# Two cross-attention layers in one kernel: layer-0 scores over 128 zero-padded rows, and matmul steps moved between score matmuls

**Profile.** The page is one execution under the profiler, slowest core; times in us unless marked ns, Lnnn a source line. Parts: engine busy times, 40 slices in busy tenths (PEclk is TensorE's granted clock), DMA queues, the critical chain, the costliest instruction groups (busy, mean ns, idle before and its releaser), DMA issues.

```text
span 1278.9 us, 31973 instructions
## 1 busy us (share of the span) xinstructions
PE 1198.4 (94%) x9896; PEld 926.6 (72%) x9896; DVE 799.2 (62%) x2385; ACT 748.8 (59%) x2163; POOL 258.7 (20%) x280
## 2 busy tenths in 40 slices
PE   4899999999999999999999999999999999999976
PEld 4667786777778777777777777777777777777754
DVE  3365667666576666756666575766757576675634
ACT  3274646747475674747567574756747475674733
POOL 2222213121121311112121111312121131211200
PEclk9899999999999999999999999999999999999986
DMA  7664626447362744735274473526447363653500
GB/s 230 183 167 91 160 69 157 102 101 179 78 167 61 158 109 97 183 78 160 64 155 117 97 183 73 160 69 143 129 86 193 69 158 77 134 138 85 143 1 7
DMA packets 77821, 153.77 MB, mean 120 GB/s; under 512 B 10384, under 2 KB 47056, under 8 KB 77152
## 3 DMA queue, kind: packets, MB, share of 16 engines
q1 hardware_dynamic: 77792, 153.40, 49.5%
HBM read 113.72 MB, written 39.65 MB: 120 GB/s over the span
## 4 chain that ended last, share of the span: by engine, by line
PE 78%; issue 9%; ACT 5%; DVE 4%; DMA 2%; DVEq 0%; POOL 0%; ACTq 0%; SPq 0%; POOLq 0%
PE PJ L354 21%; PE TP L405 14%; PE SCO L391 8%; PE OA L425 5%; PE PJ L457 5%; PE SCO L634 5%; PE PJ L367 4%; PE SCO L449 4%; PE SCO L395 3%; ACT PR L980 3%; PE SCO L354 2%; DVE SCO L762 2%; PE OA L430 1%; PE SCO L621 1%; ACT PT L993 1%
## 5 line engine op out<-in xcount | busy, mean ns | idle before, releaser
L980 ACT ACTIVATE PR<-SCO,MN 100x361 f32<-100x361 f32 x768 | 425.3, 564 | 209.6 <-DVE MN L762 209.5
L762 DVE CUSTOM_DVE_ANT_0 SCO<-SCO,MK 100x361 f32<-100x361 f32 x768 | 398.7, 552 | 170.5 <-PE SCO L391 137.1
L405 PE MATMUL TP<-ident,PR 100*128 100x100 f32 x2304 | 270.1, 254 | 8.5 <-ACT PT L993 6.1
L405 PEld LDWEIGHTS TP<-ident,PR 100*128 100x128 f32 x2304 | 234.5, 143 | 59.0 <-issue 12.3
L993 ACT ACTIVATE PT<-TP 121x600 f32<-121x600 f32 x256 | 172.3, 673 | 51.1 <-PE TP L405 50.8
L980 ACT ACTIVATION_READ_ACCUMULATOR PR<-SCO,MN 100x1 f32 x768 | 156.7, 204 | 0.0
L774 DVE COPY PT<-TP 121x600 f32<-121x600 f32 x128 | 100.2, 783 | 74.9 <-PE TP L405 73.7
L391 PE MATMUL SCO<-K0S,Q0S 64*100 64x362 f32 x512 | 128.6, 407 | 7.3 <-ACT PR L980 6.3
L395 PE MATMUL SCO<-K1S,Q1S 128*100 128x362 f32 x256 | 94.2, 403 | 27.9 <-ACT PR L980 23.4
L762 DVE DVE_READ_ACCUMULATOR2_ANT MN<- 100x1 f32 x768 | 109.0, 142 | 0.0
L354 PE MATMUL PJ<-TH,WK1h 128*128 128x364 f32 x256 | 92.2, 360 | 1.2 <-DVE WK1l L836 0.9
(11 more groups left out here) (138 smaller groups left out, 1821.6 us busy)
## 6 DMA issues: line engine op xcount, KB each, us to landing
K1S<-k_scr SPq DMA_DIRECT2D x128, 364.0 KB, 6.0
k_scr<-K1HL SPq DMA_DIRECT2D x64, 364.0 KB, 2.5
Q0S<-q_scr SPq DMA_DIRECT2D x128, 100.0 KB, 4.0
K0S<-k_scr SPq DMA_DIRECT2D x64, 182.0 KB, 4.9
AT<-ctx_cols SPq DMA_DIRECT2D x16, 722.0 KB, 9.3
V<-ctx_rows SPq DMA_DIRECT2D x16, 484.0 KB
q_scr<-QHL SPq DMA_DIRECT2D x16, 400.0 KB, 2.5
k_scr<-KHL SPq DMA_DIRECT2D x32, 182.0 KB, 3.0
```

Source lines behind the costliest of these rows:

```text
L405: last = pe.transpose(TP[:, k % 2, c * T:(c + 1) * T], PR[0:T, k % NPR, c * SP:c * SP + P], ident[0:T, 0:T])
L762: dve.tensor_tensor_reduce(out=bank, in0=bank, in1=mask[0:T, :], scale=scale, scalar=3.4e38, op0=ALU.add, op1=ALU.min, accum_out=MN[0:T, k ...
L980: act.activation(PR[0:T, k % NPR, 0:S], SCO[0:T, k % 3, 0:S], ACT.Exp, bias=MN[0:T, k:k + 1], scale=-1.0, accum_out=SM[0:T, k:k + 1]).then ...
```

**Timings so far.**

| what | before |
|---|---|
| median of 3 runs (lowest to highest) | 1279.66 us (1279.44 to 1281.32) |
| the profiled execution: its own time, span | 1280.66 us, 1278.9 us |
| TensorE matmul (PE) busy | 1198.4 us, 94% |
| VectorE, ScalarE busy | 799.2 us (62%), 748.8 us (59%) |
| chain that ended last, by engine | PE 78%, issue 9%, ScalarE 5%, VectorE 4%, DMA 2% |
| interval from one key step to the next, from one layer-1 value step to the next, full clock | 0.16 us, 0.24 us |
| first score; PE busy and granted clock, 0 to 60 us | 56.4 us; 38.8 us; 1.00, 1.00, 0.86, 0.50, 0.96, 1.00 in the six stretches of 10 us |
| wait of the score matmul at 61.41 us | 3.37 us |
| PE busy and granted clock, last batch, 1227 to 1246 us | 12.73 us; 0.81 |
| the same, 1246 to 1262 us (its layer-1 pairs) | 13.23 us; 0.50 |
| the same, 1262 to 1279 us (tail) | 9.89 us; 0.88 |
| six transposes in the last batch, half clock, full clock | 1.23 us, 0.68 us |
| final output product, last batch; the same in two calls in the loop | 5.22 us; 1.97 us each |

**Task.**

```python
# layer 0: 32 query heads, 8 key/value heads, head size 16
q, k, v = x @ Wq + bq, c @ Wk + bk, c @ Wv + bv
attn = softmax(q k^T / 4 + mask)                  # 32 x 100 x 361
y = layernorm(attn v @ Wo + bo + x) * gamma + beta
# layer 1: 16 heads, head size 32
a = layernorm(c) * ln_gamma + ln_beta
attn = softmax((y Wq1^T)(a Wk1^T)^T / sqrt(32))   # 16 x 100 x 361
out = y + tanh(gate) * ((attn (a Wv1^T)) @ Wo1^T)
```

**Modification.** Layer-0 scores now contract over all 128 partitions. The query tile Q0S has two versions, one for each half, and the other half of each is zero. In layer 1, the key steps of the next batch stand between the two scores of a pair and not behind both, and the copies of transposed probabilities stand between the pair's two exponentials (ScalarE) or two mask operations (VectorE). In batch 0 the first scores are issued as soon as layer 0 has its operands; the centring of the layer-1 value weights, and all 48 key steps, come between the pairs. In the last batch, where there is no next batch to project for, `repeated_keys` makes projections into a PSUM bank that nothing reads. To make room, several tiles now share memory (the layer-0 key halves with K1HL, V0T with K1F, the transposed x with Y, the raw key weights with WO0), with waits for that.

```diff
-        KHL = sb("KHL", [P, 2, SW], F32R)
-        V0T = sb("V0T", [P, SC * SP])
+        KHL = K1HL[:, 1, :, :]
+        V0T = K1F[:, 0:SC * SP]
-        XT = sb("XT", [P, C, T])
+        XT = Y[:, 0:C * T].rearrange("p (c t) -> p c t", c=C)
-        Q0S = sb("Q0S", [P, 4, GR, T], F32R)
+        Q0S = sb("Q0S", [P, 2, 4, GR, T], F32R)
-        WK1_raw = PT_flat[:, 0:C * D].rearrange("p (c n) -> p c n", c=C)
+        WK1_raw = WO0
...
+        FIRST_K1_STEPS = spans({2: 7, 3: 7, 4: 7, 5: 7, 6: 7, 7: 7, 8: 6})
+        FIRST_V1_STEPS = spans({9: 6, 10: 6, 11: 6, 12: 6, 13: 6, 14: 4, 15: 2})
...
-                    pe.matmul(dst, Q0S[64 * G:64 * G + 64, j, 2 * gh + gl, :], K0S[64 * G:64 * G + 64, j, 0:SE],
+                    pe.matmul(dst, Q0S[:, G, j, 2 * gh + gl, :], K0S[:, j, 0:SE],
                               start=True, stop=True).then_inc(scored, 1)
...
+            def repeated_keys(n):
+
+                for i in range(n):
+                    pe.matmul(PJ[:, 1, 0:SW], WK1h[:, i % C, 0:P], TH[:, i % C, :], start=True, stop=True)
...
-            pe.wait_ge(k1w_l, 1)
-            for i in range(K1_AHEAD):
-                if i == 3 * C:
-                    pe.wait_ge(q0_l, 4)
-                elif i == 6 * C:
-                    pe.wait_ge(k1_f, 1)
-                keys1(0, i)
...
+                    if first:
+                        first_keys1_steps(p)
+                    else:
+                        keys1_steps(b, p)
                     values1_steps(b, first, p)
+                    if first and p == 0:
+                        values1_bias()
+                    elif first and p == 1:
+                        pe.wait_ge(q0_l, 4)
+                        values1_means()
...
+                else:
+                    pe.wait_ge(v1_ev, 3 * b + 2)
+                    repeated_keys(4)
                 transpose_probs(b, 14)
                 if more:
                     queries0(range(4, 10))
+                else:
+                    repeated_keys(6)
...
+                else:
+                    repeated_keys(18)
                 for c in range(C):
                     if c % 2 == 0:
                         pe.wait_ge(y_ok, 2 * b + c // 2 + 1)
...
-                    for k in (2 * p, 2 * p + 1):
-                        if k >= 35:
-                            pe.wait_ge(prob, NH * b + k - 2)
-                        score(b, k)
+                    if p > 17:
+                        pe.wait_ge(prob, NH * b + 2 * p - 2)
+                    score(b, 2 * p)
+                    if more and p in K1_EARLY:
+                        for i in range(*K1_EARLY[p]):
+                            if i == 3 * C:
+                                pe.wait_ge(v0_ev, b + 2)
+                            elif i == 6 * C:
+                                pe.wait_ge(k1_f, 4 * b + 5)
+                            keys1(b + 1, i)
+                    elif not more:
+                        repeated_keys(3)
+                    if p > 16:
+                        pe.wait_ge(prob, NH * b + 2 * p - 1)
+                    score(b, 2 * p + 1)
...
-                    if more and p in K1_EARLY:
-                        for i in range(*K1_EARLY[p]):
-                            if i == 3 * C:
-                                pe.wait_ge(v0_ev, b + 2)
-                            elif i == 6 * C:
-                                pe.wait_ge(k1_f, 4 * b + 5)
-                            keys1(b + 1, i)
...
             for p in (NPAIR - 2, NPAIR - 1):
+                repeated_keys(4)
                 transpose_probs(NB - 1, p)
+            repeated_keys(4)
             out_half(NB - 1, 5, range(6))
...
                 for p in range(L0P + 1, NPAIR):
                     exps(b, 2 * p - 2)
-                    exps(b, 2 * p - 1)
                     if p in (19, 21, 23):
                         probs_out(b, p - 3)
+                    exps(b, 2 * p - 1)
```

More of the change, by code:

```diff
@@ L80, in two_layer_cross_attention @@
         RSB, KB, VBC, GB, ONES = (sb("RSB", [P, SW]), sb("KB", [P, C]), sb("VBC", [P, C]), sb("GB", [P, D]),
-                                  sb("ONES", [P, P]))
+                                  sb("ONES", [P, 1]))
         K1S = sb("K1S", [P, NJ, C, SW], F32R)
@@ L145, in two_layer_cross_attention @@
                                               sem("k1_b"), sem("y_b"))
-        pool_zero = sem("pool_zero")
+        pool_zero, q0_zero = sem("pool_zero"), sem("q0_zero")
         ct_h, ct_h2, ct_l, ct_l2, th_free = sem("ct_h"), sem("ct_h2"), sem("ct_l"), sem("ct_l2"), sem("th_free")
@@ L241, in spread_heads0 @@
                             at = 64 * par + 32 * hl + 16 * copy
-                            dst = Q0S[at:at + 16, :, :, :].bitcast(F32).rearrange("d i g t -> d (i g t)")
+                            dst = Q0S[at:at + 16, par, :, :, :].bitcast(F32).rearrange("d i g t -> d (i g t)")
                             sp.dma_start(dst, src).then_inc(qld[par], 16)
@@ L269, in _ @@
             sp.dma_start(WQ0[:, :, :], wq0).then_inc(l_q1, 16)
-            sp.dma_start(XT[:, :, :], x_cols[0]).then_inc(l_xt, 16)
+            sp.dma_start(XT, x_cols[0]).then_inc(l_xt, 16)
             sp.dma_start(V1_flat[:, C * P:2 * C * P], wv0.rearrange("p c n -> p (c n)")).then_inc(l_v0, 16)
@@ L275, in _ @@
             load_ctx_rows(0)
-            sp.dma_start(PT_flat[:, 0:C * D], wk1.rearrange("p c n -> p (c n)")).then_inc(l_k1, 16)
+            sp.dma_start(WK1_raw[:, :, :], wk1).then_inc(l_k1, 16)
             sp.dma_start(ROWS[:, :], rows.partition_broadcast(P)).then_inc(l_row, 16)
@@ L284, in _ @@
             sp.dma_start(R0[0:T, :], x_rows[0]).then_inc(l_xn, 16)
+            sp.wait_ge(wk_c, C)
+            sp.dma_start(WQ1[:, :, :], wq1).then_inc(l_o, 16)
+            sp.wait_ge(k1w_l, 1)
             for G in range(2):
@@ L289, in _ @@
                                  wo0[32 * j:32 * j + 32, 2 * G:2 * G + 2, :]).then_inc(l_o, 16)
-            sp.wait_ge(wk_c, C)
-            sp.dma_start(WQ1[:, :, :], wq1).then_inc(l_o, 16)
             sp.wait_ge(wv_c, C)
             sp.dma_start(WO1[:, :, :], wo1).then_inc(l_o, 16)
-            store_keys1(0, 0)
-            store_keys1(0, 1)
             def batch(b, first):
[L298 to L301, removed]
+                if not first:
+                    sp.wait_ge(scored, NH * b - 8)
+                    load_keys1(b, 0)
                 sp.wait_ge(ct_l, b + 1)
@@ L304, in batch @@
                 load_ctx_cols(b + 1)
+                if first:
+                    sp.wait_ge(c_st, 3)
+                    load_ctx_rows(1)
+                    sp.wait_ge(q0_mm, 1)
+                    sp.dma_start(XT, x_cols[1]).then_inc(l_xt, 16)
+                    store_keys1(0, 0)
+                    store_keys1(0, 1)
+                    load_keys1(0, 0)
                 sp.wait_ge(mk1_a, b + 1)
@@ L307, in batch @@
                 sp.dma_start(MU[0:T, :], mask1[b + 1].partition_broadcast(T)).then_inc(l_mk1, 16)
-                wait_from(sp, pv, NHALF * b)
-                sp.wait_ge(c_st, 3 * b + 3)
-                load_ctx_rows(b + 1)
+                if not first:
+                    sp.wait_ge(pv, NHALF * b)
+                    sp.wait_ge(c_st, 3 * b + 3)
+                    load_ctx_rows(b + 1)
                 store_keys1(b, 2)
@@ L315, in batch @@
                     sp.wait_ge(fin, b)
+                    sp.wait_ge(q0_mm, b + 1)
+                    sp.dma_start(XT, x_cols[b + 1]).then_inc(l_xt, 16)
                     sp.dma_start(out[b - 1], R0[0:T, :]).then_inc(ost, 16)
@@ L462, in rstd_rows @@
                 pe.wait_ge(dg, q + 1)
-                pe.matmul(OA[:, 0:SC * SP], ONES[0:SP, :], DG[0:SP, :], start=True, stop=True).then_inc(rs_mm, 1)
+                pe.matmul(OA[:, 0:SC * SP], ONES[0:SP, :].to_broadcast([SP, P]), DG[0:SP, :], start=True, stop=True).then_inc(rs_mm, 1)
             def keys1(q, i):
@@ L509, in _, with values1_bias, values1_means, first_keys1_steps @@
             for c in range(C):
-                last = pe.matmul(SCO[:, 0, :], ONES[:, :], WQ1[:, c, :], start=c == 0, stop=c == C - 1)
+                last = pe.matmul(PJ[:, 0, :], ONES[:, :].to_broadcast([P, P]), WQ1[:, c, :], start=c == 0, stop=c == C - 1)
             last.then_inc(wk_cm, 1)
-            pe.wait_ge(l_v1, 16)
-            for m in range(C):
-                for c in range(C):
[L515 to L522, removed]
-            pe.wait_ge(k1w_l, 1)
-            for i in range(K1_AHEAD):
-                if i == 3 * C:
-                    pe.wait_ge(q0_l, 4)
-                elif i == 6 * C:
-                    pe.wait_ge(k1_f, 1)
-                keys1(0, i)
[L530 to L533, removed]
+            def values1_bias():
+                pe.wait_ge(l_v1, 16)
+                for m in range(C):
+                    for c in range(C):
+                        last = pe.matmul(TP[:, 0, m:m + 1], WV1_raw[:, c, m * P:(m + 1) * P], B1[:, c:c + 1],
```

(127 more changed lines are left out.)

**Predicted.** TensorE, busy for 94% of the span, was taken as the bound; 35 (padding) + 14 (layer 1) + 5 (start) + 7 (last batch) = 61 us, shaded to 58 us, gave 1222 us, range 1201 to 1247 us.

**Effect.** Run time went down by 3.2%.

The changed kernel takes 1238.36 us (median of 4 runs, 1237.53 to 1239.31) beside 1280.09 us for the kernel before (median of 4 runs, 1279.44 to 1281.32): a ratio of 0.9676, interval 0.9664 to 0.9688, or 42 us less. The forecast was 1222 us, within 1201 to 1247 us; the gain was forecast at 58 us.

What follows compares the result with a forecast made beforehand.

Steps and rivals of the forecast that it cites:

- the strongest counter-case: Layer-0 pairs: overlapping 64-row scores become serial, 0.16 us more a pair, 41 us, less 20 us, giving 1300 us; slower: 0.04.
- 35 us, all on the path: Layer-0 scores: padding saves about 0.2 us for each pair a step follows, 16 x 11 x 0.2 = 35 us.
- pairs followed by a transpose or an output product: Layer 0: these pairs save 0.15 us ahead and lose it behind, as two 128-row scores do not overlap.
- The count of 11 gaining pairs: Layer 0: 11 of 16 pairs are followed by a step and save about 0.2 us each.
- Half of the 27.9 us of waits: Layer 1: key steps between the heads fill second scores' waits for exponentials; half the idle time taken, 14 us.
- The 5 us forecast for the start: Batch 0: TensorE's waits go and VectorE's weight work moves off the start, about 5 us.
- TensorE's waits of 3.4 us and smaller ones go: Batch 0: these TensorE waits vanish, part of the about 5 us for the start.
- 7 us for the clock: Last batch: unread projections that fill the waits keep the clock up, about 7 us, less what they delay.
- The shading of 3 us: Whole kernel: the summed gain of 61 us was shaded to 58 us.

**Why the prediction was right in direction, and 16 us too far.**

**The main cause.** Padding the layer-0 scores to 128 rows is the largest part of the 42 us: with the scores alone put back on 64 rows the kernel took 1261.11 us, not 1238.36 us, and 1.43 us more in each loop batch. The gain lies at the two changes between scores that use 64 rows of the array and matmuls that use all of it or nearly all. The measured intervals say where: a 64-row pair starts 0.61 us (in some places 0.66 us) after the six transposes begin, a 128-row pair 0.46 us (0.51 us); the value step behind a 64-row pair takes 0.33 us, behind a 128-row pair 0.23 us. Against this a 64-row pair takes 0.34 us and a 128-row one 0.39 us. Net, 0.17 to 0.20 us for a pair. The Trainium skill, page "TensorEngine Tiling (Array Packing)", section "Key Properties", says that "Changing tiling mode (not just tile) drains the TensorE"; the 0.15 us ahead of the pair and the 0.10 us behind it agree with that. The runs show these intervals and not what the engine does in them. Next to padding, the place of the layer-1 key steps is worth 11 us and the unread projections of the last batch 8 to 10 us, each by a run with that alone put back.

**Right: that the two heads do not cost double.** Losing the overlap of the two 64-row scores was the strongest counter-case. It costs 0.05 us a pair, less than the switch.

**The step that failed: "35 us, all on the path".** The term was worked out as 16 batches times 11 pairs times 0.2 us, on the ground that TensorE hardly waits in layer 0. Alone, padding brought 21 to 23 us. The sum itself comes out where nothing waits: with mask operation and exponential cut to 128 columns, so that banks come free early, the same padding brought 37.6 us (one run of each), 31.3 us of it in the 14 loop batches, where the forecast's share is 30.6 us. With whole rows, TensorE arrives earlier than ScalarE can free the bank for the second score: the idle time before the layer-0 scores rose from 7.3 to 19.7 us, and some pairs got no shorter (2.23 us both ways) or longer (2.66 to 2.86 us). The profile before had warned of it: in four pairs of a batch the next matmul came 0.58 to 0.92 us after the first score instead of 0.33 to 0.43 us, a wait hidden inside the pair, whose idle column shows 0.18 us at most. Two pairs of one batch of the kernel before, the first with such a wait and the second without, neither with idle time in its row:

```profile
587.94 0.85 PE L391 MATMUL SCO<-K0S,Q0S 64*100 64x362 f32 x2
...
590.27 0.41 PE L391 MATMUL SCO<-K0S,Q0S 64*100 64x362 f32 x2
```

That TensorE was busy for 94% did not mean that each pair was bound by it.

**Half wrong: which pairs gain.** The prediction gave nothing to pairs followed by a transpose or an output product. It is right for products with the values (2.17 us both ways), which use 32 columns of the array for each output; my reading is that they change its shape behind any score, padded or not. It is wrong for the two pairs followed by the output projection of the batch before, which uses the whole array: 2.76 to 2.58 us. It is also wrong for the one pair followed by transposes, which got shorter by 0.14 us with whole rows (2.65 to 2.51 us) and by 0.11 us with short ones (2.20 to 2.09 us). The count of 11 gaining pairs held by luck: steps stand in 11 pairs of a batch, but directly behind the scores in only 9 of them, and the two before the output projection make up the number.

**Layer 1: right in mechanism, and in size by luck.** Half of the 27.9 us of waits was taken as the gain, 14 us in 16 batches. The layer-1 stretch of a loop batch fell by 0.84 us, 11.8 us in 14 batches; with the key steps alone put back behind both scores the kernel took 1249.53 us, 11 us more. Half was a guess that came out: the scores' waits fell by 20 us and not by 14 us, but the transposes' waits for VectorE's copy, which the forecast left out, rose from 8.5 to 22.3 us, and went back to 8.5 us with the steps.

**Start: a trade, with less in it than forecast.** The first score comes at 42.22 us and not at 56.38 us, but the work that stood ahead of it now stands between the pairs, and layer 0 of the first batch takes 57.70 us instead of 47.30 us. All in all batch 1 begins 4.35 us earlier. The 5 us forecast for the start were meant to come on top of the padding's share of that batch; padding brought nothing there with whole rows, and 4.4 us with mask operation and exponential cut to 128 columns: the pairs of the first batch wait for ScalarE and VectorE, which do the weights' work at the same time (TensorE stands idle for 1.60 us before the score at 57.14 us). The step "TensorE's waits of 3.4 us and smaller ones go" did not come true: from the first score to the first score of batch 1 TensorE was idle for 7.2 us before (79.44 us less 72.20 us busy) and for 7.0 us after (89.25 less 82.24). No run puts the start back alone.

**Last batch: the clock was the right cause, the gain is smaller.** It takes 86.90 us instead of 93.50 us, 6.6 us less, where 7 us for the clock and 3 us as the batch's share of padding and layer 1 were forecast. Without the unread projections the kernel took 1247.95 us and its last batch 97.21 us, so they bring 9.6 us by the medians and 10.3 us in the profiled executions. The kernel before had less to lose: its clock was at 0.88 in its last 17 us, where the kernel without the projections had 0.62 in its last 14 us. Why the clock came back later there stays open.

**The sum.** Forecast and found, by stretch: layer 0 of the 14 loop batches 30.6 us (14/16 of 35) and 18.1 us; their layer 1 12.3 us and 11.8 us; the rest of them 0 and 1.1 us; start and last batch 12 us and their share of the other terms, 6.1 us, against 4.35 + 6.60 us. That is 61 us against 41.9 us; of the difference 12.5 us are lost in the layer 0 of the loop and 7.2 us at the start and in the last batch. The shading of 3 us was too little, but the range held the time.

**What to carry to other kernels.**

Where small-contraction matmuls stand between matmuls that fill the array, measure the interval from the start of the one before to the start of the second one after: padding with zeros to the full height can be cheaper than two changes of shape, even though two packed matmuls then no longer overlap. Before counting such a saving for every repetition, look at the waits inside each repetition and not at the busy share: a saving on TensorE is worth nothing where the release of its output bank comes last. In a last iteration that has lost its filler work, filler whose result nobody reads can pay, if it stands where TensorE waits anyway; where TensorE does not wait, it costs its own time.

**What the runs showed of the hardware that was not expected.**

- Going from 100-row transposes to a 128-row score costs nothing that shows (0.46 us from the start of six transposes), going to a 64-row score costs 0.15 us more (0.61 us). So the two row counts, 100 and 128, need not be equal.
- The time from a pair's start to a product that uses 32 columns of the array is 0.48 us behind a 128-row pair and 0.34 us behind a 64-row pair. The 0.14 us of difference is what the padding had saved ahead of the pair, and it brings nothing there.
- In the last batch the clock fell where TensorE stood idle. Apart from the unread projections TensorE's work is the same in both kernels; without them, with idle stretches of up to 2.98 us it fell to 0.50 and the time from the first layer-1 score to the end was 38.1 us; with the projections in their place it stayed at 1.00 and that time was 29.5 us. The Trainium skill, page "TensorE: Matmul & The Clock Gate", section "What's actually happening", tells of two states, 1.2 GHz for an idle and 2.4 GHz for a busy array; the levels of 0.50 and 1.00 here agree.
- Work that nobody reads is free only where it fills waits. From the output product of layer 0 to the first layer-1 score it took the place of a loop batch's real work in the same time (14.66 us in the last batch, 14.65 us in a loop batch), and without it this stretch took 17.29 us, at a granted clock of 0.79. In the layer-0 pairs of the last batch, at a granted clock of 1.00 with and without it, it made the stretch 0.88 us longer (42.71 us against 41.83 us).
